# A top-2 mixture-of-experts stage: gathering token rows by tile and adding results in DRAM

## What was changed

The last stage gets a function of its own. The normalised rows and, beside each, its eight gated expert shares are written to DRAM in token order. Slots are worked out as before, with prefix sums made by matrix products and by masked reductions, and then inverted: one-hot tables in bf16 (a slot's low seven bits against its block of 128) are multiplied to give each slot's token (39 blocks). Each tile's rows and shares are gathered by indirect transfers through this map. The shared expert's first products run while VectorE routes, and are copied to SBUF; its remaining steps follow the map, with the addition on GpSimd. Tokens plus the shared expert are written to the output first; each tile's results, scaled on ScalarE by their shares, are then added to the output in DRAM by indirect transfers that accumulate, each tile's after the last tile's have landed.

```diff
+def stage_top2(core, a, plan):
...
+    BLOCKS = 2 * full + half
+    NONE = 2 * T
+    gate = core["gate_ffn"][:, 3:4]
+    ROW = D + E
+    xn_rows = nc.dram_tensor(f"{name}_xn", [T, ROW], F32, kind="Internal").ap()
+    out_rows = a["out"].rearrange("b t d -> (b t) d")
...
+            def _(sp):
+                for h in range(2):
+                    at = slice(h * TILES // 2, (h + 1) * TILES // 2)
+                    sp.dma_start(xn_rows.rearrange("(t p) d -> p t d", p=P)[:, at, 0:D], core["xn"][:, at, :]).then_inc(xn_sent, 16)
+                sp.wait_ge(shares_made, 1)
+                sp.dma_start(xn_rows.rearrange("(t p) d -> p t d", p=P)[:, :, D:ROW], shares[:, :, :]).then_inc(xn_sent, 16)
...
+                sp.wait_ge(owners_made, 1)
+                for t in range(2):
+                    load_w1(t)
+                    load_w2(t)
+                for q in range(PAIRS):
+                    sp.wait_ge(s_added, q + 1)
+                    sp.dma_start(a["out"].rearrange("b (t p) d -> p (b t) d", p=P)[:, 2 * q:2 * q + 2, :],
+                                 core["x"][:, 2 * q:2 * q + 2, :]).then_inc(begun, 16)
...
+                def shared_add(q):
+                    pool.wait_ge(s_out_stored, q + 1)
+                    x2 = pair_of(core["x"], q)
+                    nc.gpsimd.tensor_tensor(x2, x2, so[:, q % 2, :], ALU.add).then_inc(s_added, 1)
+                def gather(t):
+                    if t >= 2:
+                        pool.wait_ge(rows_turned, t - 1)
+                        pool.wait_ge(weighed, t - 1)
+                    for u in range(units(t)):
+                        at = blocks_through[t] + u
+                        pool.indirect_dma_start(xr[:, t % 2, u, :], None, xn_rows,
+                                                bass.IndirectOffsetOnAxis(ap=place[:, at:at + 1], axis=0),
+                                                bounds_check=T - 1, oob_is_err=False).then_inc(rows_in[t % 2], 16)
+                def scatter_add(t):
+                    pool.wait_ge(y_stored, t + 1)
+                    if t >= 1:
+                        pool.wait_ge(added, 16 * blocks_through[t])
+                    for u in range(units(t)):
+                        at = blocks_through[t] + u
+                        pool.indirect_dma_start(out_rows, bass.IndirectOffsetOnAxis(ap=place[:, at:at + 1], axis=0),
+                                                yt[:, t % 2, u, :], None, bounds_check=T - 1, oob_is_err=False,
+                                                compute_op=ALU.add).then_inc(added, 16)
+                pool.wait_ge(xn_sent, 48)
+                pool.wait_ge(places_made, 1)
+                gather(0)
+                gather(1)
+                for q in range(PAIRS):
+                    shared_add(q)
+                pool.wait_ge(begun, 16 * PAIRS)
+                for t in range(tiles):
+                    if t + 2 < tiles:
+                        gather(t + 2)
+                    if t >= 2:
+                        scatter_add(t - 2)
+                scatter_add(tiles - 2)
+                scatter_add(tiles - 1)
+                pool.wait_ge(added, 16 * BLOCKS)
...
+                def shared_output(q):
+                    pe.wait_ge(s_hid_stored, SC * (q + 1))
...
+                def count():
+                    pe.wait_ge(made, 12)
+                    pe.wait_ge(chosen, 1)
+                    every = hots[:, :, :].rearrange("p t e -> p (t e)")
+                    nc.tensor.matmul(ps[:, 6, 0:P], ones[:, :], every, start=True, stop=True).then_inc(counted, 1)
+                    nc.tensor.matmul(ps[:, 5, 0:P], tri[:, :], every, start=True, stop=False)
+                    for n in range(1, TILES):
+                        last = nc.tensor.matmul(ps[:, 5, n * E:P], ones[:, :], every[:, 0:P - n * E],
+                                                start=False, stop=(n == TILES - 1))
+                    last.then_inc(ranked, 1)
+                for n in range(SC * PAIRS):
+                    if n == 2 * SC:
+                        count()
+                    shared_hidden(n)
+                for n in range(2 * TILES):
+                    if n % (TILES // 2) == 0:
+                        pe.wait_ge(spread, n // (TILES // 2) + 1)
+                        pe.wait_ge(in_row, 1)
+                    last = nc.tensor.matmul(ps[:, 7, 0:2 * BLOCKS], low_hot[:, n, :],
+                                            spot[:, n].rearrange("p a b -> p (a b)"),
+                                            start=(n == 0), stop=(n == 2 * TILES - 1))
+                last.then_inc(mapped, 1)
...
+                    pe.wait_ge(rows_stored, t + 1)
+                    for f in range(FC):
+                        if t >= 1 or f >= 4:
+                            pe.wait_ge(hid_stored, FC * t + f - 3)
+                        if t == 0 and f == 2:
+                            pe.wait_ge(s_out_stored, PAIRS)
...
+                for q in range(PAIRS):
+                    if q == PAIRS - 2:
+                        pe.wait_ge(places_made, 1)
+                        turn(0)
+                    shared_output(q)
+                for t in range(tiles):
+                    hidden(t)
+                    if t + 1 < tiles:
+                        turn(t + 1)
+                    if t >= 1:
+                        output(t - 1)
+                output(tiles - 1)
...
+                def shared_copy(n):
+                    act.wait_ge(s_hid_ready, n + 1)
+                    copy_bank(nc, su(n), ps[:, n % 4, :]).then_inc(s_copied, 1)
+                def shared_silu(n):
+                    act.wait_ge(s_clipped, n + 1)
+                    nc.scalar.activation(su(n)[:, 0:PAIR], su(n)[:, 0:PAIR], ACT.Silu).then_inc(s_silued, 1)
+                def shared_store(q):
+                    act.wait_ge(s_out_ready, q + 1)
+                    if q >= 2:
+                        act.wait_ge(s_added, q - 1)
+                    nc.scalar.activation(so[:, q % 2, :], ps[:, 2 + q % 2, :], ACT.Copy, scale=gate).then_inc(s_out_stored, 1)
...
+                def store_y(t):
+                    p = t % 2
+                    act.wait_ge(out_ready, t + 1)
+                    act.wait_ge(weighed, t + 1)
+                    if t >= 2:
+                        act.wait_ge(added, 16 * blocks_through[t - 1])
+                    for u in range(units(t)):
+                        at = blocks_through[t] + u
+                        last = nc.scalar.activation(yt[:, p, u, :], ps[:, 4 + p, u * D:(u + 1) * D], ACT.Copy, scale=share[:, at:at + 1])
+                    last.then_inc(y_stored, 1)
+                for n in range(SC * PAIRS):
+                    shared_copy(n)
+                act.wait_ge(found, 1)
+                act.wait_ge(made, 12)
+                nc.scalar.activation(spot[:, :, 1, :], hit[:, :, :], ACT.Copy, scale=in_tile[:, 0:1]).then_inc(in_row, 1)
+                for q in range(PAIRS):
+                    for f in range(SC):
+                        shared_silu(SC * q + f)
+                    if q >= 2:
+                        shared_store(q - 2)
+                store_rows(0)
+                shared_store(PAIRS - 2)
+                shared_store(PAIRS - 1)
+                for t in range(tiles):
+                    silu(t)
+                    if t + 1 < tiles:
+                        store_rows(t + 1)
+                    if t >= 1:
+                        store_y(t - 1)
+                store_y(tiles - 1)
...
+                def steps_of(n, x):
+                    tt(steps[:, n], x[:, :].unsqueeze(1).to_broadcast([P, E, E]), up_to[:, :, :], ALU.mult)
+                def running_sums(n):
+                    reduce(sums[:, n, :], steps[:, n], AX_X, ALU.add)
...
+                stt(flat(slot), flat(slot_hi), float(-P), flat(slot), ALU.mult, ALU.add)
+                tt(hit[:, :, :], iota_hi[:, :].unsqueeze(1).to_broadcast([P, 2 * TILES, BLOCKS]),
+                   flat(slot_hi).unsqueeze(2).to_broadcast([P, 2 * TILES, BLOCKS]), ALU.is_equal).then_inc(found, 1)
+                dve.drain()
+                for k in range(2):
+                    tt(spot[:, k * TILES:(k + 1) * TILES, 0, :], hit[:, k * TILES:(k + 1) * TILES, :],
+                       first_token[:, :].unsqueeze(2).to_broadcast([P, TILES, BLOCKS]), ALU.mult)
+                for n in range(0, 2 * TILES, TILES // 2):
+                    tt(low_hot[:, n:n + TILES // 2, :], iota_lo[:, :].unsqueeze(1).to_broadcast([P, TILES // 2, P]),
+                       flat(slot)[:, n:n + TILES // 2].unsqueeze(2).to_broadcast([P, TILES // 2, P]), ALU.is_equal).then_inc(spread, 1)
+                tt(own[:, :, :], iota_e[:, :].unsqueeze(1).to_broadcast([P, tiles, E]),
+                   owner_f[:, :].unsqueeze(2).to_broadcast([P, tiles, E]), ALU.is_equal)
+                dve.wait_ge(mapped, 1)
+                ts(place_f[:, :], ps[:, 7, BLOCKS:2 * BLOCKS], float(NONE), None, ALU.add)
+                dve.drain()
```

(30 more changed lines are left out.)

323 lines of the change are left out of this document (added).

## The program it belongs to

```python
xn = (xf - mu) * rsqrt(var + LN_EPS) * ln_gamma + ln_beta
probs = softmax(xn @ router_w)                       # 8 experts
topv, topi = top_k(probs, 2)
topv = topv / sum(topv, axis=-1, keepdims=True)
comb = sum(one_hot(topi, 8) * topv[..., None], axis=1)
for e in range(8):
    out = out + comb[:, e:e + 1] * _swiglu(xn, gate_up_w[e], down_w[e])   # hidden width 1024
out = out + _swiglu(xn, shared_gate_up_w, shared_down_w)                  # hidden width 256
x = x + tanh(g_ffn[3]) * out
```

## The kernel as it stood

| | |
|---|---|
| time, median of 3 runs | 2481.65 us (2478.6 to 2481.68) |
| profiled execution, its own time | 2500.86 us |
| its span | 2498.9 us |
| mean granted TensorE clock | 0.901 |
| busy: TensorE | 2010.9 us (80%) |
| busy: VectorE | 1357.9 us (54%) |
| busy: ScalarE | 919.3 us (37%) |
| busy: GpSimd | 462.1 us (18%) |

### Profiler output for the unedited kernel

One profiled execution on the slowest core, in us unless ns is written; L12 is line 12 of the kernel. 1 busy time (PEld: TensorE's weight loads), 2 busy tenths in 40 slices (PEclk: granted clock), 3 DMA queues, 4 the chain that ended last, 5 costly groups with the idle time before them and its releaser, 6 DMA issues. The chain is left out here.

```text
span 2498.9 us, 36048 instructions
## 1 busy us (share of the span) xinstructions
PE 2010.9 (80%) x12060; PEld 1506.2 (60%) x12060; DVE 1357.9 (54%) x3346; ACT 919.3 (37%) x1826; POOL 462.1 (18%) x1074
## 2 busy tenths in 40 slices
PE   6992984467868587999999989699796399999991
PEld 4661873344444454666666678556684378888991
DVE  4871006525754765888888848677265332222332
ACT  4220321112325346888888722233332022222230
POOL 0223012030121122222222231102500500000005
PEclk9996995678979799999999999899897699999996
DMA  2004431000002177333333030200002414455673
GB/s 88 1 1 151 159 109 35 13 13 14 1 5 26 45 201 187 86 86 86 85 86 86 10 116 1 45 20 1 14 1 85 168 49 175 176 176 177 224 286 112
DMA packets 164437, 212.28 MB, mean 85 GB/s; under 512 B 39127, under 2 KB 128660, under 8 KB 158128
## 3 DMA queue, kind: packets, MB, share of 16 engines
q1 hardware_dynamic: 156288, 189.83, 25.6%
q0 software_dynamic: 7264, 20.31, 2.5%
q10 hardware_dynamic: 720, 0.07, 0.0%
HBM read 166.42 MB, written 44.04 MB: 84 GB/s over the span
## 5 line engine op out<-in xcount | busy, mean ns | idle before, releaser
L2414 DVE TENSOR_REDUCE l3s_mx<-banks 128x1 f32<-128x1024 f32 x256 | 308.5, 1216 | 29.5 <-PE banks L2313 28.9
L1012 PE MATMUL banks<-l3f_xrt,l3f_w 128*128 128x256 f32 (+1 forms) x1536 | 275.6, 340 | 2.7 <-issue 1.5
L2313 PE MATMUL banks<-l_stack 128*128 128x512 bf16 x1024 | 262.8, 381 | 11.9 <-PEq L44 11.9
L1012 PEld LDWEIGHTS banks<-l3f_xrt,l3f_w 128*128 128x128 f32 x1536 | 248.0, 191 | 28.3 <-issue 3.1
L1302 DVE TENSOR_SCALAR l3f_sg<-banks 128x256 f32<-128x256 f32 (+1 forms) x192 | 72.0, 375 | 280.9 <-PE banks L1012 280.9
L222 PE MATMUL banks<-ident,xn_tokens 128*128 128x128 f32 x320 | 64.8, 338 | 171.5 <-DVE xn_tokens L211 146.2
L222 PEld LDWEIGHTS banks<-ident,xn_tokens 128*128 128x128 f32 x320 | 46.1, 171 | 195.0 <-DVE xn_tokens L211 124.7
L2405 ACT ACTIVATE x_features<-banks,l3s_mx 128x1024 f32<-128x1024 f32 x128 | 142.6, 1114 | 25.4 <-DVE l3s_mx L2414 23.7
L2405 ACT ACTIVATE xn_tokens<-banks,l3s_mx 128x1024 f32<-128x1024 f32 x128 | 142.6, 1114 | 18.7 <-DVE l3s_mx L2414 18.6
L2313 PEld LDWEIGHTS banks<-l_stack 128*128 128x128 bf16 x1024 | 100.3, 98 | 79.8 <-issue 14.9
L1077 ACT ACTIVATE l3f_sg<-l3f_sg 128x256 f32<-128x256 f32 (+1 forms) x192 | 72.2, 376 | 206.6 <-DVE l3f_sg L1302 206.6
(11 more groups left out here) (543 smaller groups left out, 3707.8 us busy)
## 6 DMA issues: line engine op xcount, KB each, us to landing
l3f_w<-in_L_ffn_gate_up_w_dram SPq DMA_DIRECT2D x24, 2048.0 KB, 7.8
l3f_w<-in_L_ffn_down_w_dram SPq DMA_DIRECT2D x24, 1024.0 KB
l0f_w<-in_L_ffn_W_dram SPq DMA_DIRECT2D x16, 1024.0 KB, 5.6
l_stack<-l_q_part SPq DMA_DIRECT2D x64, 256.0 KB, 5.8
l_stack<-l_k_part SPq DMA_DIRECT2D x64, 256.0 KB, 11.1
l_q_part<-l_stack SPq DMA_DIRECT2D x24, 256.0 KB, 3.0
l_k_part<-l_stack SPq DMA_DIRECT2D x24, 256.0 KB, 3.7
l3f_rows<-l3f_zero SPq DMA_DIRECT2D x13, 384.0 KB, 3.9
```

The costliest lines, as they stand in the source:

```text
L1012: last = nc.tensor.matmul(ps[:, f % 4, h * PAIR:h * PAIR + size], w1_sb[:, p, dc, h * FF + f * P:h * FF + (f + 1) * P], xrt[:, p, dc, 0:si ...
L2313: last = nc.tensor.matmul(ps[:, 2 * (v % SCORES) + h, :], stack[p][0][s][:, r, si * P:(si + 1) * P], stack[p][1][s][:, r, h * 512:(h + 1) ...
L2414: nc.vector.tensor_reduce(mx[:, v % RING:v % RING + 1], ps[:, 2 * (v % SCORES):2 * (v % SCORES) + 2, :].rearrange("p a n -> p (a n)"), AX_ ...
```

## On the chip

Run time went down by 2.7%.

The changed kernel takes 2413.72 us (median of 4 runs, 2412.36 to 2415.75) against 2480.12 us before: a ratio of 0.9733, 95% interval 0.9716 to 0.975, or 66.4 us off. The forecast was 2397 us, between 2370 and 2435.

The account below looks back on a forecast made before the run. The prediction took TensorE to set the last stage's time only in the middle, with waits for rows moving through DRAM before and after. Saving 45 us at the front and 40 at the end, about 85, gave 2397 us, between 2370 and 2435.

Parts of the forecast that it names:

- The end: After the last product: 53.4 us without a product before, about 13 us for the last two tiles' adds after; 40 us saved.
- The front: Last slot known to first expert product in the last stage: 72.9 us before, 27 us after; 45 us saved.
- The 27 us: Estimate from slots to first product: tables 9 us, four gathers at most 6 us, and the rest of the shared expert.
- The products: Expert products of the last stage stay unchanged, 10.8 us per 128-row tile; gathers, adds and share step fit in that.
- The way to a slower kernel: Accumulating transfers chained by tile: at 22 us each, 24 would end past 2525 us, about 2510 us timed; slower 0.07.

## Looking back

### Why the prediction was right in its direction and 17 us too far

**The main cause of the 66.4 us** is that the wait for the gathers at the end of the kernel is gone: with only that end put back into the changed kernel it took 2455.6 us, so the end is worth 41.9 us. The rest, 24.5 us, is the front, where four gathers through a map replace 32 scatters and the routing itself got shorter. The kernel before, profiled once more without the disturbance, gives the whole sum (us):

| stretch | before | after | saved |
|---|---|---|---|
| start of the trace to first expert product | 2005.5 | 1983.1 | 22.4 |
| first to last expert product | 418.5 | 416.0 | 2.5 |
| last expert product to end | 53.3 | 11.7 | 41.6 |
| span | 2477.3 | 2410.8 | 66.5 |

**The end: right.** The forecast took 53.4 us without a product before and 13 us for the last two adds, 40 us saved; 11.7 us remained, 41.6 us saved. No row had priced the 13 us, so that they came out is in part luck.

**The front: the wrong term.** The forecast read from the trace that the first product started 72.9 us after the last slot was known, took 27 us for what replaces that, and put the difference, 45 us, into the sum. The 72.9 us were wrong. They held 22.6 us in which VectorE waited for no event in the trace, the longer part (13.56 us) marked as an unnamed queue and quoted by the forecast as a wait while the scatters are issued. Profiled again, the same kernel had no such wait, took 2479.3 us, and started its first product at 2005.5 us, 48.6 us after the slots. Without its shared expert, which the stall had held up, it was no faster (2479.7 us, ratio 1.0006). So the timed runs do not hold the stall, and measured from the second trace the front saves 22.4 us instead of 45.

**The 27 us: right by luck.** The first product came at 1983.1 us, 26.8 us after the 1956.3 that the forecast counted from. But the forecast left the routing as it was, and in the changed kernel the slots are known earlier. The last step of the slots on VectorE's timeline, in the second trace of the kernel before and then in the changed kernel:

```profile
1956.76 0.17 DVE L1269 CAST l3f_slot<-l3f_slot_f 128x16 int32<-128x16 f32 x1
```

```profile
1947.51 0.18 DVE L1846 CAST l3f_slot_i<-l3f_slot 128x32 int32<-128x32 f32 x1
```

From the slots to the first product the changed kernel took 35.4 us, not 27; the 8.6 us by which its slots came ahead of 1956.3 hid the miss. The forecast had 9 us for tables and 6 for gathers, which leaves 12 for the rest of the shared expert; from the written map (1962.4 us) to the first product it was 20.7. Of the 22.4 us at the front, 13.16 lie between the slots and the first product, 7.89 in a shorter routing, and 1.35 in the stages ahead of it, which the change does not touch. These parts are read from two traces; no run took them apart.

**What should have shown it.** The table of the kernel before had both numbers: the profiled execution took 2500.86 us and the timed runs 2481.65. An excess of 19.2 us means that a trace holds about that much that the forecast time does not, and a wait with no releaser in the trace is the first place to look. The same trace also has the last scatter issued by 1998.3 us, 30.9 us before the first product, so the scatters were not what the product waited for there.

**The products: nearly.** They were forecast unchanged and became 2.5 us shorter, nearly all of it in the first tile's hidden layer: 16.26 us before (in the second trace), with TensorE granted 0.55 of its full clock in the first 5 us, and 13.81 us at 1.00 after. The gathers, adds and share steps did fit beside them.

**The way to a slower kernel** was that each tile's chained add might take 22 us to land. The adds landed in 2.7 to 7.7 us (median 5.4), against 10.8 us for a small tile, and from 2020 to 2399 us TensorE was busy without a pause.

What stays open is why VectorE stood still in that one execution. The second trace has the same scatters beside the same VectorE steps and no stall, so the overlap alone does not cause it.

### What to carry to other kernels

Before a wait of a trace goes into a sum, compare the profiled execution's own time with the timed runs: 19 us too many here, and a 22.6 us wait with no releaser. Look for such a wait in a second profile, or take out the work that it held up; where the timed runs do not move, the wait does not set their time. When the longer of two parallel chains is cut, the shorter one sets the time: the shared expert was free beside 32 scatters and cost 12.65 us beside four gathers.

### What the runs showed of the hardware

GpSimd's additions held up VectorE's clips from SBUF to SBUF. VectorE's timeline of the changed kernel, and then GpSimd's:

```profile
1969.24 3.29 DVE L1871 TENSOR_SCALAR l3f_ht<-l3f_ht 128x256 f32<-128x256 f32 x1
...
1972.79 0.28 DVE L1871 TENSOR_SCALAR l3f_ht<-l3f_ht 128x256 f32<-128x256 f32 x1
...
1973.86 1.35 DVE L1871 TENSOR_SCALAR l3f_ht<-l3f_ht 128x256 f32<-128x256 f32 x1
...
1976.01 1.36 DVE L1871 TENSOR_SCALAR l3f_ht<-l3f_ht 128x256 f32<-128x256 f32 x1
...
1977.63 1.36 DVE L1871 TENSOR_SCALAR l3f_ht<-l3f_ht 128x256 f32<-128x256 f32 x1
```

```profile
1969.88 2.49 POOL L1487 TENSOR_TENSOR x_tokens<-x_tokens,l3f_so 128x512 f32<-128x512 f32 x2
1973.64 1.43 POOL L1487 TENSOR_TENSOR x_tokens<-x_tokens,l3f_so 128x512 f32<-128x512 f32 x1 [1.27 <-ACT l3f_so L1660]
1975.72 1.50 POOL L1487 TENSOR_TENSOR x_tokens<-x_tokens,l3f_so 128x512 f32<-128x512 f32 x1 [0.65 <-ACT l3f_so L1660]
1977.44 1.40 POOL L1487 TENSOR_TENSOR x_tokens<-x_tokens,l3f_so 128x512 f32<-128x512 f32 x1 [0.22 <-ACT l3f_so L1660]
```

The clip (L1871) takes 0.28 us alone, and 1.35, 1.36, 1.36 or 3.29 us beside an addition, ending about 0.15 us after it: at 1977.37 against 1977.22, and at 1972.53 against 1972.37. The Trainium skill, "SBUF — State Buffer", section "SBUF: two separate sides", says that a VectorE operation in a two-port mode and a GpSimd operation share one port pair as an exclusive lock: whichever starts first holds it for the whole instruction, and the other waits. The trace agrees for the three clips that began after an addition, by their 1.35 and 1.36 us against 0.28. The long one is recorded 0.64 us ahead of its addition, so what held it until then is not shown, and no run shows in which mode the clip ran. On the chain of waits to the first product these four clips take 7.0 us, where four undisturbed ones take 0.8; so by estimate some 6 us of the front are the price of placing the shared expert's additions on GpSimd. No run moved them elsewhere. The kernel before, which clipped from PSUM, ran its L1276 in 0.42 us beside GpSimd's scatters; GpSimd added nothing there, so this does not show what an addition does to a clip from PSUM.

An add of 128 rows of 1 KB into DRAM took GpSimd 1.58 us to issue (median of 39), against 0.97 us for one of the scatters before, and landed 2.69 us after its issue once the weight loads were over.

TensorE's granted clock was lower after a stretch with little work, in the second trace of the kernel before. The columns of a window are its length, busy us and instructions of each engine (TensorE, its weight loads, VectorE, ScalarE, GpSimd), granted clock, DMA share and GB/s:

```profile
1998.50:2005.40 6.90, 1.13 (x5) 0.71 (x4) 0.75 (x1) 1.02 (x2) 0.42 (x1) 0.84 0.30 99
2005.50:2010.50 5.00, 5.00 (x13) 4.01 (x14) 0.42 (x1) 0.42 (x1) 0.00 (x0) 0.55 0.01 3
2010.50:2021.70 11.20, 11.20 (x54) 9.81 (x53) 4.51 (x12) 2.50 (x6) 0.00 (x0) 1.00 0.00 0
```

TensorE had 1.13 us of work in the 6.9 us before its first product; the next 5 us were granted 0.55, near the lower of its two levels (1.2 of 2.4 GHz), and 13 of its products ran in them; the 11.2 us behind those were granted 1.00. In the changed kernel TensorE was busy for 3.62 of the 4 us before its first product, and the first tile's hidden layer was granted 1.00 throughout:

```profile
1979.00:1983.00 4.00, 3.62 (x17) 3.22 (x18) 0.99 (x3) 2.59 (x5) 2.09 (x2) 1.00 0.39 131
1983.10:1996.90 13.80, 13.80 (x66) 12.11 (x66) 4.94 (x13) 3.60 (x8) 1.61 (x2) 1.00 0.11 38
```
